# Decoder layer on one core: absolute sums and rows shared out anew, silu for the first tile

## The edit

- `weight_abs`: of the four chunks of w_gate, ScalarE summed 0, 1 and 3 and VectorE 2; now ScalarE sums 0 and 1 (both in step 1) and VectorE 2 and 3, the first of them at the head of its step 0.
- VectorE makes the low parts of two of the three row groups of the context of sequence 5 (128x1024 and 82x512) instead of one; GpSimd makes only the first.
- VectorE takes the first half of sequence 1's score maximum ahead of `wx_lo` and of `sel`; `add_scan(0)` ahead of `weight_scale(0)`.
- In `both(5, 4)` and for tile 0, VectorE works on `p_lo` (the low part of the transposed probabilities) right after the batch statistics, ahead of their aggregation and of the minimum. TensorE does the small tile's down product before the last three products of tile 2's, and the sum of its groups right behind them, ahead of the scores of sequence 6.
- Tile 0's gate is ScalarE's Silu, with a product on VectorE; two one-column activations (`table`) choose ScalarE's function before and after.

```diff
--- before.py
+++ after.py
@@ -51,8 +51,8 @@
-    ABS_AT = {0: [(0, 0)], 1: [(0, 1), (0, 3)], 2: [(1, 0), (1, 1)], 3: [(1, 2), (1, 3)]}
-    ABS_COUNT = [3, 7, 11]
+    ABS_AT = {1: [(0, 0), (0, 1)], 2: [(1, 0), (1, 1)], 3: [(1, 2), (1, 3)]}
+    ABS_COUNT = [2, 6, 10]
     ROUND_AT = {2: [(0, 0), (0, 1)], 3: [(0, 2), (0, 3)], 4: [(1, 0)], 5: [(1, 1)]}
@@ -362,10 +362,13 @@
+        SILU = (0, NT - 2, NT - 1)
...
-        LAST_PART = (SMALL + 2, 2)
+        BY_VECTOR = [(SMALL + 2, 1), (SMALL + 2, 2)]
@@ -578,7 +581,7 @@
                 for n in parts:
-                    if (b, n) == LAST_PART:
+                    if (b, n) in BY_VECTOR:
                         continue
@@ -717,7 +720,7 @@
                 pe.wait_ge(wabs, ABS_COUNT[m])
-                pe.wait_ge(wabs_v, 1)
+                pe.wait_ge(wabs_v, 2)
                 pe.matmul(wall[m], ones[:, :], wsum[:, m, :], start=True, stop=True).then_inc(wall_ready, 1)
@@ -824,10 +827,10 @@
                     r, j0, j1 = ROW_PARTS[n]
-                    if (b, n) == LAST_PART:
-                        pe.wait_ge(ctx_ready_v, 1)
+                    if (b, n) in BY_VECTOR:
+                        pe.wait_ge(ctx_ready_v, BY_VECTOR.index((b, n)) + 1)
                     elif b >= WHOLE_PV:
-                        pe.wait_ge(ctx_ready, 3 * (b - WHOLE_PV) + n + (0 if b > LAST_PART[0] else 1))
+                        pe.wait_ge(ctx_ready, 3 * (b - WHOLE_PV) + n + 1 - (len(BY_VECTOR) if b > SMALL + 2 else 0))
                     for j in range(j0, j1):
@@ -972,8 +975,9 @@
                 if f - 1 == SMALL:
+                    down_small(bank[4])
                     down(f - 2, bank[5], KI - 3, KI)
-                    down_small(bank[4])
+                    sum_groups(bank[3])
                 else:
@@ -981,7 +985,6 @@
                     turn_q3(f, True)
-                    sum_groups(bank[3])
                 else:
@@ -1217,8 +1220,11 @@
+            def table(function):
+                act.activation(spare[:, :], eps[:, :], function).then_inc(passed_a, 1)
@@ -1348,14 +1354,16 @@
             q_hi(4)
+            table(ACT.Silu)
             copy_x2(0)
...
             scale_y(2)
-            tanh_gate(0, 0, 0, first=True)
+            silu_gate(0, 0, 0)
             y_hi(2)
             for c in range(1, NC):
-                tanh_gate(0, c, 0, first=True)
+                silu_gate(0, c, 0)
             cols_hi(4, 0)
+            table(ACT.Exp)
             softmax(3)
@@ -1365,8 +1373,7 @@
-            act.activation(spare[:, :], eps[:, :], ACT.Silu).then_inc(passed_a, 1)
+            table(ACT.Silu)
             for c in range(NC):
@@ -1533,19 +1540,21 @@
                 if j == 0:
+                    weight_abs(0, 2)
                     rows_lo(SMALL)
...
                     normalise(SMALL + 3)
-                    weight_abs(0, 2)
+                    weight_abs(0, 3)
                 if j == 1:
...
                 if j == 2:
-                    weight_scale(0)
                     add_scan(0)
...
                     add_scan(j - 1)
+                if j == 2:
+                    weight_scale(0)
                 if j == KD + 1:
@@ -1608,7 +1617,9 @@
                 ln3_sum(f, par)
-                ln3_mean(f, par)
+                ln3_bn(f)
+                ln3_mean(f)
+                ln3_low(f)
@@ -1617,13 +1628,17 @@
-            def ln3_mean(f, par):
-                n, n0 = P, LN3 * f
+            def ln3_bn(f):
                 dve.wait_ge(x2_ready, f + 1)
-                dve.bn_stats(stats[0:n, 0, :], x2_bank(f)[0:n, :]).then_inc(ln3_step, 1)
-                dve.wait_ge(ln3_step, n0 + 1)
+                dve.bn_stats(stats[0:P, 0, :], x2_bank(f)[0:P, :]).then_inc(ln3_step, 1)
+            def ln3_mean(f):
+                dve.wait_ge(ln3_step, LN3 * f + 1)
                 dve.sem_inc(passed, 1)
-                dve.bn_aggr(mv[0:n, 0, :], stats[0:n, 0, :]).then_inc(mv3_ready, 1)
+                dve.bn_aggr(mv[0:P, 0, :], stats[0:P, 0, :]).then_inc(mv3_ready, 1)
+            def ln3_low(f):
+                dve.tensor_reduce(low[0:P, :], x2_bank(f)[0:P, :], AX.X, ALU.min).then_inc(ln3_step, 1)
@@ -1633,7 +1648,6 @@
                 n, n0 = P, LN3 * f
-                dve.tensor_reduce(low[0:n, :], x2_bank(f)[0:n, :], AX.X, ALU.min).then_inc(ln3_step, 1)
                 dve.wait_ge(mv3_ready, f + 1)
@@ -1658,7 +1672,7 @@
-                if f >= NT - 2:
+                if f in SILU:
                     dve.tensor_scalar(sg[par][0:n, :], fac[0:n, :], winv[0:n, 0:1], None, ALU.mult).then_inc(sg_ready, 1)
@@ -1678,7 +1692,7 @@
                 hc = hid[0:n, c * 512:(c + 1) * 512]
-                dve.wait_ge(t_ready, NC * f + c + 1)
+                dve.wait_ge(t_ready, NC * (f - 1) + c + 1)
@@ -1689,10 +1703,19 @@
+            def hidden_silu(f, c):
+                n = ROWS[f]
+                hc = hid[0:n, c * 512:(c + 1) * 512]
+                dve.wait_ge(pg_ready, NC * f + c + 1)
+                dve.wait_ge(up_mm, NC * f + c + 1)
+                dve.tensor_tensor(hc, hc, gu_bank(f, c)[1][0:n, :], ALU.mult).then_inc(hid_ready, 1)
+                hidden_max(f, c)
...
                 n, hc = ROWS[f], hid[:, 0:512]
-                dve.wait_ge(t_ready, NC * f + NC)
+                dve.wait_ge(t_ready, NC * f)
                 dve.scalar_tensor_tensor(hc, tt[0][:, :], 1.0, gu_bank(f, 0)[0], ALU.add, ALU.mult).then_inc(pg_ready, NC)
@@ -1810,8 +1833,17 @@
-                ln3_stats(f, f % 2)
-                p_lo(b)
+                ln3_sum(f, f % 2)
+                ln3_bn(f)
+                if f - 1 == SMALL:
+                    p_lo(b)
+                    ln3_low(f)
+                    ln3_mean(f)
+                else:
+                    ln3_mean(f)
+                    p_lo(b)
+                    ln3_low(f)
                 ln3_quant(f, f % 2)
@@ -1822,10 +1854,11 @@
                 if f == SMALL:
-                    r, j0, j1 = ROW_PARTS[LAST_PART[1]]
-                    dve.wait_ge(ctx_hi_ready, 3 * (b - WHOLE_PV) + 3)
-                    dve.tensor_tensor(ctx_lo[b % 2][0:r, j0:j1, :], ctx_raw[b % 2][0:r, j0:j1, :], as_f32(ctx_hi[0:r, j0:j1, :]),
-                                      ALU.subtract).then_inc(ctx_ready_v, 1)
+                    for _, n in BY_VECTOR:
+                        r, j0, j1 = ROW_PARTS[n]
+                        dve.wait_ge(ctx_hi_ready, 3 * (b - WHOLE_PV) + n + 1)
+                        dve.tensor_tensor(ctx_lo[b % 2][0:r, j0:j1, :], ctx_raw[b % 2][0:r, j0:j1, :], as_f32(ctx_hi[0:r, j0:j1, :]),
+                                          ALU.subtract).then_inc(ctx_ready_v, 1)
                     hidden_small(f)
@@ -1864,6 +1897,7 @@
             weight_round(2, 3)
+            softmax_max(1, 0)
             dve.wait_ge(wx_hi_ready, 1)
@@ -1874,7 +1908,6 @@
             dve.wait_ge(wstep, 10)
-            softmax_max(1, 0)
             y_lo(0, 0)
@@ -1884,19 +1917,22 @@
-            ln3_stats(0, 0)
+            ln3_sum(0, 0)
+            ln3_bn(0)
             p_lo(2)
+            ln3_low(0)
+            ln3_mean(0)
             softmax_inv(2)
...
             softmax_max(3, 0)
-            hidden(0, 0)
+            hidden_silu(0, 0)
             y_lo(2, 0)
-            hidden(0, 1)
+            hidden_silu(0, 1)
             y_lo(2, 1)
             q_lo(4)
-            hidden(0, 2)
-            hidden(0, 3)
+            hidden_silu(0, 2)
+            hidden_silu(0, 3)
             softmax_max(3, 1)
```

## What the kernel has to compute

```python
def _L0_attn_ref(x, Wg, bg, Wv, bv, Wd, bd):
    g = jnp.einsum('bsd,ed->bse', x, Wg) + bg        # v, d likewise
    x_scan = jax.nn.sigmoid(g) * jnp.tanh(v)
    a = 0.001 + 0.998 * jax.nn.sigmoid(d)
    return _scan_causal(x_scan, a)                   # h = a * h + x, row by row
def _L0_xattn_ref(query, key, value, attn_mask, Wq, Wk, Wv):
    ...
    scores = jax.nn.softmax(dot, axis=-1)
    y = jnp.einsum('nst,nte->nse', scores, v)
def _L0_ffn_ref(x, w_gate, w_up, w_down):
    def _weight_quant(w):
        scale = 1.0 / jnp.clip(jnp.mean(jnp.abs(w)), 1e-05)
        wq = jnp.clip(jnp.round(w * scale), -1.0, 1.0) / scale
    def _act_quant(x):
        scale = 127.0 / jnp.clip(jnp.max(jnp.abs(x), axis=-1, keepdims=True), 1e-05)
        xq = jnp.clip(jnp.round(x * scale), -128.0, 127.0) / scale
    gate = jax.nn.silu(_bitlinear(x, w_gate))
    up = _bitlinear(x, w_up)
    return _bitlinear(gate * up, w_down)
x = x + _L0_attn_ref(_layernorm(x), ...)
x = x + _L0_xattn_ref(_layernorm(x), ctx_1024, ctx_1024, mask, ...)
x = x + _L0_ffn_ref(_layernorm(x), ...)
```

## Where the time went without the edit

| what | value |
|---|---|
| time, median of 3 | 286.76 us (286.75 to 287.42) |
| profiled execution: its time, its span | 286.76 us, 284.8 us |
| TensorE matmul busy | 271.3 us (95%), granted clock 1.0 in all slices |
| VectorE busy | 206.7 us (73%) |
| ScalarE busy | 155.3 us (55%) |
| GpSimd busy | 107.9 us (38%) |
| TensorE busy of 40 to 50 us | 8.99 us |
| TensorE busy of 110 to 120 us | 9.01 us |
| TensorE busy of 150 to 160 us | 8.59 us |
| TensorE busy of 210 to 220, 220 to 230 us | 9.11, 8.73 us |
| ScalarE idle before the copy of tile 0's x (138.66 us) | 3.46 us |
| ScalarE idle before the exponentials of sequence 3 (152.44 us) | 3.04 us |

### One profiled run, no edit

One profiled execution on the slowest core, in us unless ns is written; L12 is line 12 of the kernel. 1 busy time (PEld: TensorE's weight loads), 2 busy tenths in 40 slices (PEclk: granted clock), 3 DMA queues, 4 the chain that ended last, 5 costly groups with the idle time before them and its releaser, 6 DMA issues.

```text
span 284.8 us, 4154 instructions
## 1 busy us (share of the span) xinstructions
PE 271.3 (95%) x1474; PEld 197.7 (69%) x1486; DVE 206.7 (73%) x475; ACT 155.3 (55%) x245; POOL 107.9 (38%) x76
## 2 busy tenths in 40 slices
PE   6999999999999999899998999999998899999996
PEld 6689998999997694447566558647766547655454
DVE  2768869998976795614699797788784798645673
ACT  1557299920685332338454844754765753744761
POOL 1106650003002000018724783495197491733610
PEclk9999999999999999999999999999999999999999
DMA  6999991059159981538553135451736310001002
GB/s 237 393 375 419 319 417 60 1 166 387 38 167 348 355 283 44 200 106 274 145 206 104 11 132 175 139 143 37 263 117 217 95 48 0 0 0 39 1 1 76
DMA packets 23411, 46.58 MB, mean 164 GB/s; under 512 B 1354, under 2 KB 9802, under 8 KB 22366
## 3 DMA queue, kind: packets, MB, share of 16 engines
q1 hardware_dynamic: 23390, 46.31, 47.7%
HBM read 44.66 MB, written 1.64 MB: 163 GB/s over the span
## 4 chain that ended last, share of the span: by engine, by line
PE 56%; DVE 18%; DMA 7%; POOL 5%; SPq 4%; ACT 4%; issue 4%; DVEq 0%
PE bank L890 12%; PE bank L634 8%; DMA raw<-in_w_gateT 7%; PE bank L636 7%; PE bank L635 7%; PE bank L833 4%; POOL ctx_lo L585 3%; PE bank L951 3%; PE psS L799 2%; PE psS L634 2%; PE psS L635 2%; PE psS L636 2%; DVE w_gate L1483 2%; DVE scanT L1442 1%; PE bank L939 1%
## 5 line engine op out<-in xcount | busy, mean ns | idle before, releaser
L576 POOL TENSOR_TENSOR ctxT_lo<-ctxT_raw,ctxT_hi 128x1448 fp32r<-128x1448 f32 (+1 forms) x10 | 33.1, 3316 | 46.0 <-ACT ctxT_hi L1163 46.0
L585 POOL TENSOR_TENSOR ctx_lo<-ctx_raw,ctx_hi 128x1536 fp32r<-128x1536 f32 (+2 forms) x17 | 41.8, 2484 | 12.0 <-ACT ctx_hi L1170 12.0
L890 PE MATMUL bank<-w_up,h3T 128*128 128x512 bf16 x86 | 22.6, 379 | 0.1
L634 PE MATMUL bank<-hT_hi,w_lo 128*128 128x384 f32 (+1 forms) x64 | 22.5, 352 | 0.0
L890 PE MATMUL bank<-w_gate,h3T 128*128 128x512 bf16 x84 | 22.1, 379 | 0.2
L636 PE MATMUL bank<-hT_hi,w_hi 128*128 128x384 f32 (+1 forms) x64 | 22.0, 343 | 0.0
L635 PE MATMUL bank<-hT_lo,w_hi 128*128 128x384 f32 (+1 forms) x64 | 21.9, 342 | 0.0
L561 POOL TENSOR_SCALAR veps<-mv 128x3 f32<-128x3 f32 (+1 forms) x4 | 2.1, 519 | 50.0 <-DVE mv L1393 50.0
L569 POOL TENSOR_TENSOR w_lo<-w_raw,w_hi 128x512 fp32r<-128x512 f32 x9 | 12.4, 1401 | 19.1 <-ACT w_hi L1103 19.1
L1218 ACT ACTIVATE tt<-bank,col 128x512 f32<-128x512 f32 x17 | 11.6, 685 | 12.8 <-PE bank L890 11.7
L951 PE MATMUL bank<-w_down,hidT 128*128 128x512 bf16 x74 | 17.4, 379 | 0.8 <-ACT hidT L1264 0.5
(11 more groups left out here) (239 smaller groups left out, 752.9 us busy)
## 6 DMA issues: line engine op xcount, KB each, us to landing
ctx_raw<-in_ctx_rows SPq DMA_DIRECT2D x7, 1280.0 KB
ctxT_raw<-in_ctx_cols SPq DMA_DIRECT2D x7, 724.0 KB, 4.7
ctxT_raw<-in_ctx_cols SPq DMA_DIRECT2D x7, 720.0 KB, 8.9
raw<-in_w_gateT SPq DMA_DIRECT2D x1, 4096.0 KB, 20.2
raw<-in_w_downT SPq DMA_DIRECT2D x1, 4096.0 KB, 14.8
w_down<-in_w_upT SPq DMA_DIRECT2D x2, 1024.0 KB, 20.4
raw_rest<-in_w_upT SPq DMA_DIRECT2D x2, 1024.0 KB, 24.5
x<-in_x SPq DMA_DIRECT2D x2, 768.0 KB, 8.1
```

The source lines that it names most:

```text
L576: pool.tensor_tensor(ctxT_lo[:, :, t0:t1], ctxT_raw[:, :, t0:t1], as_f32(ctxT_hi[:, :, t0:t1]), ALU.subtract).then_inc(ctxT_ready[hf], 1)
L585: pool.tensor_tensor(ctx_lo[par][0:r, j0:j1, :], ctx_raw[par][0:r, j0:j1, :], as_f32(ctx_hi[0:r, j0:j1, :]), ALU.subtract).then_inc(ctx_re ...
L634: pe.matmul(dst, w_lo, x_hi, start=start, stop=False)
L890: mm = pe.matmul(gu_bank(f, c)[i][0:n, :], h3T[f % 2][:, k, 0:n], w[:, k, c * 512:(c + 1) * 512], start=(k == 0), stop=(k == KD - 1))
```

## Timing with the edit

Change in run time: +0.5%.

The changed kernel takes 288.05 us (287.67 to 288.77, six runs) against 286.75 us of the kernel before (285.97 to 287.42, six runs): a ratio of 1.005, 95% interval 1.0033 to 1.0067. It is 0.5% slower, where 283.4 us were forecast. The profiled execution took 287.77 us, with a span of 285.9 us. In each of the six runs of the changed kernel TensorE's mean granted clock was 0.994; in runs of the kernel before it was 0.999 or 1.0.

What follows compares the result with a forecast made beforehand. TensorE was taken to set the end, busy 271.3 of 284.8 us, so only its gaps could be won: 0.9 + 0.3 + 1.0 + 0.7 + 0.8 = 3.7 us, taken as 3.4, giving 283.4 us, range 281.9 to 285.3.

Steps and rivals of the forecast that it cites:

- the one at sequence 5: Sequence 5: GpSimd loses its second row piece, so TensorE's 0.9 us wait for the transposed context goes; 0.7 us kept.
- the scan: Step 3 of the scan: TensorE's 0.7 us wait for VectorE's addition, with a shorter transposed-rows wait; 0.9 us gained.
- the maximum taken ahead: TensorE's 1.0 us wait for the score maximum falls away, but exponentials stay bound to VectorE; 0.3 us kept.
- the silu: Tile 0: VectorE loses four 0.69 us operations; TensorE's waits for sequence 3's exponentials and at the hidden tile go; 1.0 us.
- The new order at 223 us: At 223 us TensorE waits 1.1 us; low probabilities start 0.5 earlier and the group sum fills part; 0.8 us gained.
- The counter-case: ScalarE's function changes miss its idle time, exponentials late, row work delays small tile, scan gain lost: 287.7 us; slower 0.04.

## Looking back

### Why the prediction was wrong

**The cause of the outcome.** VectorE was given a second group of context rows (128x1024) beside a small one (82x512), and the two held it for 5.15 us, 3.80 of them for the small one. That made the small tile's rounding late; TensorE waited 1.8 us for it and 0.4 us for the operand behind it, and its clock was at half for about 3.4 us (217.9 to 221.3 us), which cost some 1.6. With that one group given back, the kernel took 284.48 us instead of 288.05; with only that group moved in the kernel before, 289.31 instead of 286.69.

**The step that failed** is the one at sequence 5: "so the wait of 0.9 for the transposed context goes, less what VectorE's longer piece costs the small tile: 0.7". The first half happened: the wait of 0.9 is gone, and the lead (how much earlier than in the kernel before TensorE begins the same work) grew from 2.1 to 2.6 us. The second half was priced at 0.2 us and cost about 4: the lead fell by 1.8 us at the transposes of the small tile's hidden values and by 2.1 more behind them, 0.4 in a second wait and about 1.6 at the lower clock. Two things were missing.

- *The length of the piece while GpSimd works.* The estimate took a short operation for granted. Both VectorE and GpSimd were reading two tensors from SBUF, and they took turns in whole instructions: VectorE's 82x512 started at 208.5 us, stood behind GpSimd's piece that ended at 211.76, and was done at 212.2. With GpSimd made to wait for it, the small piece took 0.68 us and the time fell to 284.94 us. The Trainium skill, SBUF — State Buffer, Who interferes with whom, says that the port pair is an exclusive lock held for a whole instruction, and that VectorE with two SBUF inputs contends with a GpSimd instruction that reads SBUF. The traces agree, with 3.80 against 0.68 us. The same rule had been visible before the change: the 82x512 piece took 0.89 us there, starting at 209.29 us, 0.35 us ahead of the end of GpSimd's 3.53 us piece. That is 0.35 us of waiting and some 0.5 of work: it was short because it stood just before a seam between two of GpSimd's pieces, and the larger piece put ahead of it moved it off that seam.
- *The clock behind a wait.* The prediction valued a wait at its own length. With TensorE idle for 2.2 of 4 us the granted clock went from 1.00 to 0.50 and was back at 1.00 from about 221.5 us. Products of no use put into that gap kept the clock full and brought the stretch from the small tile's transposes to the probabilities of sequence 6 from 5.1 to 3.0 us, about 1.6 of it by the clock. The Trainium skill, TensorE: Matmul & The Clock Gate, What's actually happening, gives two levels, 1.2 and 2.4 GHz; the granted clock of 0.50 and 1.00 agrees. The fall was not certain: with the second row group alone put into the kernel before, it came in two runs of four, which took 290.0 us where the others took 288.5. In the changed kernel it came in all six. Waits of 1.1 us, as the kernel before had, left the clock alone.

**What was right.** Up to the small tile the sum said 0.9 + 0.3 + 1.0 = 2.2 us, and the measured lead there is 2.1. By where the lead grows, it is 0.8 from the scan (the sums and the addition), 0.4 from the maximum taken ahead (its wait of 1.0 us went, and one of 0.7 for the exponentials of sequence 1 came, as said), 0.2 around tile 0's probabilities taken ahead (not priced; TensorE's wait of 0.4 for them went), 0.6 from the silu, where 1.0 was said. No run tried these parts one by one. Around the silu the wait for the exponentials of sequence 3 went, but the one for tile 0's rounded hidden values grew from 0.3 to 0.5 us: VectorE's rounding began at 150.57 us, inside GpSimd's piece of 148.04 to 151.37, and took 1.88 us, against 1.29 in the kernel before, where it began at 153.20, after GpSimd's piece had ended at 152.81. The new order at 223 us (TensorE's work around the small tile's down product, and VectorE's low probabilities taken earlier) was said to bring 0.8 and brings 0.5 to 0.6: the lag shrinks from 1.3 to 0.8 us, and where the second group is given back the lead grows from 2.0 to 2.6, and is 2.3 in the span. What the group sum used to fill, the wait for the small integers of tile 4, is now a bare wait of 0.6 us. The minimum that moved ahead of the low probabilities in the last sequence, which the forecast left out, seems to take 0.3 again before the end.

**The counter-case** named late exponentials and VectorE's row work holding back the small tile, 1 us each, and the loss of the scan's gain, with 287.7 us for its time. The measured 288.05 is near it, but by another sum: the exponentials were not late, the scan's gain held, and the row work alone cost 3.6 us. A slower time was given a chance of 0.04; the row of the 6.36 us of GpSimd's work right beside VectorE's new piece called for more.

### What to carry to other kernels

Before work with two SBUF inputs is moved to VectorE, read what GpSimd does at that moment: such a piece costs its own length plus what is left of GpSimd's instruction, so short pieces beside long ones are the dear ones, and an order in which GpSimd waits for VectorE can be the faster one (here 284.94 against 288.05 us, though leaving the work on GpSimd gave 284.48). A short duration in the trace before holds only for the seam at which it stood. And a wait of TensorE can have a second price in the granted clock: here one of 1.8 us, with 0.4 more behind it, cost about 1.6 us more in eight of the ten runs of two kernels and, by their full clock, nothing more in the other two, so such a wait is to be priced both ways.

### What the runs showed of the hardware

- With one operand in PSUM VectorE did not wait: while GpSimd worked from 209.25 to 215.80 us in the run that held it back, VectorE's product of an SBUF and a PSUM tensor (128x512, L1724) took 0.69 us, as in the kernel before, but its subtraction of two SBUF tensors (128x400, L1580) 2.71 us instead of 0.55.
- An operation with a single SBUF input can be held too: the rounding of tile 0's hidden values (float32 to int16, both in SBUF) took 1.88 instead of 1.29 us when it began beside a piece of GpSimd's. That this is the same lock was not tried by itself. Not every such operation is: a maximum over 128x512 in SBUF (L1726) took 0.69 us in the middle of GpSimd's piece in the run that held GpSimd back.
- The lock works both ways: GpSimd's 128x1440 piece takes about 3.3 us alone and 4.11 us in the changed kernel, where VectorE's 1.43 us piece had begun 0.49 us ahead of it.
- A change of ScalarE's function takes a load of 1.28 us, here one to the silu and one back to the exponential, and the next activation starts within 0.02 us of its end. Both loads fitted into ScalarE's idle stretches. ScalarE's timeline of the changed kernel:

```profile
134.10 1.28 ACT L1225 ACT_TABLE_LOAD   x1
...
147.98 1.28 ACT L1225 ACT_TABLE_LOAD   x1
149.28 0.20 ACT L1225 ACTIVATE spare<-eps 128x1 f32<-128x1 f32 x1
149.81 0.90 ACT L1189 ACTIVATE pr<-sm,col 100x722 f32<-100x722 f32 x1 [0.33 <-DVE col L1609]
```

The exponentials of sequence 3 start 0.33 us after ScalarE is free, held by VectorE's maximum and not by the table.
